# Second attention of a two-layer graph network: one ratio, later evictions, a halving sum

**Profiler page.** The page is one execution under the profiler, slowest core; times in us unless marked ns, Lnnn a source line. Parts: engine busy times, 40 slices in busy tenths (PEclk is TensorE's granted clock), DMA queues, the critical chain, the costliest instruction groups (busy, mean ns, idle before and its releaser), DMA issues. The chain is left out here.

```text
span 4478.7 us, 151198 instructions
## 1 busy us (share of the span) xinstructions
PE 3800.9 (85%) x64084; PEld 3042.8 (68%) x64084; DVE 3934.2 (88%) x4261; ACT 2778.0 (62%) x3290; POOL 2344.2 (52%) x1014
## 2 busy tenths in 40 slices
PE   8889788888888888888888876667599889898986
PEld 4555566666666666666666655556499889898986
DVE  5666799999999999999999988999589889888986
ACT  3333466666666666666666652222498888888885
POOL 1111598999999999999999994444000000000000
PEclk9999899999999999999999997888799999999998
DMA  6776322121221221211212204444311221222111
GB/s 215 227 230 218 83 56 47 43 57 32 57 57 33 57 49 41 56 41 48 57 32 57 56 11 145 138 144 133 130 53 42 85 85 59 71 77 85 59 68 59
DMA packets 296722, 368.77 MB, mean 82 GB/s; under 512 B 89952, under 2 KB 257248, under 8 KB 290016
## 3 DMA queue, kind: packets, MB, share of 16 engines
q1 hardware_dynamic: 296160, 359.78, 27.0%
HBM read 222.63 MB, written 137.10 MB: 80 GB/s over the span
## 5 line engine op out<-in xcount | busy, mean ns | idle before, releaser
L645 ACT ACTIVATE attend_probs<-attend_probs,const_exp_bias 128x1024 f32<-128x1024 f32 x1024 | 1178.1, 1151 | 631.3 <-DVE attend_probs L678 626.2
L678 DVE SCALAR_TENSOR_TENSOR attend_probs<-attend_s_ps,layer_clip_mask 128x1024 f32<-128x1024 f32 x1024 | 1207.7, 1206 | 101.0 <-PE attend_s_ps L594 100.4
L1410 PE MATMUL attend_acc<-attend_product,attend_positive 128*128 128x65 bf16 x8192 | 1079.9, 195 | 97.0 <-DVE attend_negative L1495 78.7
L1410 PE MATMUL attend_acc<-attend_low,attend_positive 128*128 128x65 f16 x8192 | 1079.2, 195 | 32.9 <-issue 32.9
L1410 PE MATMUL attend_acc<-attend_product,attend_negative 128*128 128x65 bf16 x8192 | 1080.2, 195 | 5.0 <-issue 5.0
L1410 PE MATMUL attend_acc<-attend_low,attend_negative 128*128 128x65 f16 x8192 | 1080.5, 195 | 1.6 <-issue 1.5
L1442 ACT ACTIVATE attend_sign<-attend_src_row,attend_factors 128x2048 int8<-128x2048 f32 x512 | 989.3, 1990 | 131.2 <-DVE attend_positive L1490 116.1
L594 PE MATMUL attend_s_ps<-attend_q_high,attend_k_split 128*128 128x512 f16 x2048 | 801.2, 391 | 274.3 <-DVE attend_probs L678 206.7
L688 DVE TENSOR_TENSOR attend_rest<-attend_probs 128x1024 f16<-128x1024 f32 x512 | 946.3, 1848 | 0.0
L1410 PEld LDWEIGHTS attend_acc<-attend_product,attend_positive 128*128 128x128 fp8e4 x8192 | 803.9, 98 | 105.4 <-issue 103.5
L1410 PEld LDWEIGHTS attend_acc<-attend_low,attend_positive 128*128 128x128 fp8e4 x8192 | 799.1, 98 | 34.7 <-issue 34.7
(11 more groups left out here) (121 smaller groups left out, 7125.7 us busy)
## 6 DMA issues: line engine op xcount, KB each, us to landing
attend_src_row<-src_rows SPq DMA_DIRECT2D x32, 1024.0 KB, 4.9
v_split<-project_v_out SPq DMA_DIRECT2D x32, 520.0 KB, 3.0
v_whole<-project_v_sum SPq DMA_DIRECT2D x32, 520.0 KB, 4.7
attend_values<-v_split SPq DMA_DIRECT2D x32, 520.0 KB, 6.9
attend_whole<-v_whole SPq DMA_DIRECT2D x32, 520.0 KB, 8.5
v_ones<-finish_v SPq DMA_DIRECT2D x16, 1040.0 KB, 7.3
attend_values<-v_ones SPq DMA_DIRECT2D x32, 520.0 KB, 3.4
project_x_in<-in_x SPq DMA_DIRECT2D x32, 512.0 KB, 5.8
```

Of the source, the lines that this page charges most:

```text
L645: nc.scalar.activation(probs[u % P_RING][:], probs[u % P_RING][:], ACT.Exp, bias=c.exp_bias[:], scale=SCALE).then_inc(probs_ready, 1)
L678: nc.vector.scalar_tensor_tensor(out=probs[u % P_RING][:], in0=s_ps[u % S_RING][:], scalar=-RAW_CLIP, in1=c.clip_mask[:, KT * j:KT * (j + ...
L1410: mm = nc.tensor.matmul(to[:, side * DV:(side + 1) * DV], matrices[side][:, j2, cols], part[:, side, j, :], start=first, stop=False, skip_ ...
```

**Timings so far.**

- time, median of 3 runs: 4479.65 us (4476.94 to 4481.85)
- the profiled execution: 4480.75 us, span 4478.7 us
- second attention, first to last main matmul: 3221.3 to 4443.4 us
- its matmuls, line 1410: 32,768
- TensorE busy from 3530 to 3680 us: 134.54 us of 150
- VectorE busy there: 132.38 us of 150
- ScalarE busy there: 127.92 us of 150
- granted TensorE clock there: 0.97 of full speed

**Task.**

```python
q = (h @ W).reshape(B, N, H, D)
e = e_src[:, :, None, :] + e_dst[:, None, :, :]
e = jnp.where(e >= 0, e, 0.2 * e)
e = jnp.where(adj > 0, e, NEG_INF)
attn = softmax(e, axis=2)
h_prime = einsum('bijh,bjhd->bihd', attn, q)
x = layernorm(x + elu(h_prime))
```

**Modification.** Only the positive side keeps its plain sum; the negative side is multiplied by one ratio exp(-0.8 max(s, 0)) per target, with s the target's sum with the largest source term, and both are divided by the same denominator. An eviction becomes two instructions per bank (scale the negative half, add the positive half), and the separate addition over the head goes. The totals are added to the positive half alone. Evictions, inversion and division move from units 0, 1 and 2 of the next head to units 2, 3 and 4. The upper halves of the products are copied into a packed tile of their own instead of being read with a stride from the float32 products, of which there is now one buffer. The total is taken by four halving additions instead of one reduction. The batch work and the two exponentials of the ELU move to later units.

```diff
-FACTORS = 5
+FACTORS = 4
-TARGET = 3
+RATIO = 3
...
-            nc.vector.tensor_scalar(small[:], total[:], SLOPE, None, ALU.mult).then_inc(dve_step, 1)
-            dve.wait_ge(dve_step, 2)
-            nc.vector.tensor_tensor(largest[:], total[:], small[:], ALU.max).then_inc(dve_step, 1)
-            dve.wait_ge(dve_step, 3)
-            nc.vector.tensor_tensor(exponents[:, 0], total[:], largest[:], ALU.subtract)
-            nc.vector.tensor_tensor(exponents[:, 1], small[:], largest[:], ALU.subtract).then_inc(exponents_ready, 1)
+            nc.vector.tensor_scalar(above[:], total[:], 0.0, None, ALU.max).then_inc(exponents_ready, 1)
...
+    EVICT_AT = G_RING - 2
...
-                            for part in (high, low[i]):
+                            for part in (high[i], low[i]):
...
-                            mm = nc.tensor.matmul(to, c.no_edge[:, cols].bitcast(F8), sums[i][:].rearrange("p s d -> p (s d)"),
+                            mm = nc.tensor.matmul(to[:, 0:DV], c.no_edge[:, cols].bitcast(F8), totals[i][:],
...
-        EXP_AFTER = (UNITS - 2, UNITS - 1)
+        EXP_AFTER = (UNITS, UNITS + 2)
...
+            def take_high(b, h):
+                dve.wait_ge(prep_step, PREP_STEPS * (H * b + h) + 2)
+                nc.vector.tensor_copy(high[h % 2][:], product[:]).then_inc(prep_step, 1)
...
+            def add_values(b, h, level):
+                width = TH >> level
+                if level == 0:
+                    pairs = values[h % 2][:, 0:width, :], values[h % 2][:, width:2 * width, :]
+                else:
+                    dve.wait_ge(prep_step, PREP_STEPS * (H * b + h) + 4 + level)
+                    pairs = total[:, 0:width, :], total[:, width:2 * width, :]
+                nc.vector.tensor_tensor(total[:, 0:width, :], *pairs, ALU.add).then_inc(prep_step, 1)
...
-                factor = factors[h][:, TARGET:TARGET + 2, tiles].rearrange("p s t -> p t s")
-                nc.vector.tensor_tensor(scaled[i][:, tiles], acc[(BANKS * h + k) % PSUM_BANKS][:, 0:count],
-                                        factor.unsqueeze(3).to_broadcast([P, count, 2, DV]), ALU.mult
-                                        ).then_inc(banks_evicted, 1)
-
-            def add_sums(b, h):
-                i = h % 2
-                dve.wait_ge(banks_evicted, PSUM_BANKS + BANKS * (H * b + h + 1))
-                nc.vector.tensor_tensor(scaled[i][:, :, 0], scaled[i][:, :, 0], scaled[i][:, :, 1], ALU.add
-                                        ).then_inc(group_added, 1)
+                factor = factors[h][:, RATIO, tiles].unsqueeze(2).to_broadcast([P, count, DV])
+                nc.vector.tensor_tensor(sums[i][:, tiles], acc[(BANKS * h + k) % PSUM_BANKS][:, 0:count, 1], factor,
+                                        ALU.mult).then_inc(negatives_scaled, 1)
+
+            def add_bank(b, h, k):
+                i = h % 2
+                dve.wait_ge(negatives_scaled, BANKS * (H * b + h) + k + 1)
+                tiles = bank_tiles(k)
+                nc.vector.tensor_tensor(sums[i][:, tiles],
+                                        acc[(BANKS * h + k) % PSUM_BANKS][:, 0:tiles.stop - tiles.start, 0],
+                                        sums[i][:, tiles], ALU.add).then_inc(banks_evicted, 1)
...
             def finish_head(b, h, q):
 
-                if q == 0:
+                if q == EVICT_AT:
                     for k in range(BANKS):
-                        evict(b, h, k)
-                elif q == 1:
-                    add_sums(b, h)
+                        scale_bank(b, h, k)
+                        if k > 0:
+                            add_bank(b, h, k - 1)
+                    add_bank(b, h, BANKS - 1)
+                elif q == EVICT_AT + 1:
                     invert(b, h)
-                elif q == 2:
+                elif q == EVICT_AT + 2:
                     divide(b, h)
 
             def prepare_head(b, h, q):
 
-                if q == 2:
-                    multiply(b, h, 0)
-                elif q == 3:
-                    multiply(b, h, 1)
-                elif q == 4:
+                if q in (1, 2):
+                    multiply(b, h, q - 1)
+                elif q == EVICT_AT + 1:
+                    take_high(b, h)
+                elif q == EVICT_AT + 2:
                     take_low(b, h)
-                elif q == 5:
-                    add_values(b, h)
-                elif q >= 6:
-                    split_total(b, h, q - 6)
+                elif q == UNITS - 2:
+                    add_values(b, h, 0)
+                    add_values(b, h, 1)
+                elif q == UNITS - 1:
+                    for level in range(2, LEVELS):
+                        add_values(b, h, level)
+                    for part in range(2):
+                        split_total(b, h, part)
 
             def finish_batch(b, h, q):
 
-                if h == 0 and q == UNITS - 2:
-                    add_x1(b, 0)
-                elif h == 0 and q == UNITS - 1:
-                    add_positive(b, 0)
-                elif h == 1 and q == 0:
+                at = UNITS * h + q - UNITS
+                if at in (1, 2):
+                    (add_x1, add_positive)[at - 1](b, 0)
+                elif at == 4:
                     add_x1(b, 1)
-                elif h == 1 and q == 1:
                     add_positive(b, 1)
-                elif h == 1 and 3 <= q < 7:
-                    take_stats(b, (q - 3) // 2, (q - 3) % 2)
-                elif h == 2 and q in (1, 2):
-                    take_moments(b, q - 1)
-                elif h == 2 and q == 4:
+                elif 6 <= at < 10:
+                    take_stats(b, (at - 6) // 2, at % 2)
+                elif at == 10:
+                    for k in range(2):
+                        take_moments(b, k)
+                elif at == 12:
                     for k in range(2):
                         take_shift(b, k)
```

More of the change, by code:

```diff
@@ L1128, in prepare_layer1 @@
         total = sb("s_plus", [P, B, H, NT], F32)
-        small = sb("s_small", [P, B, H, NT], F32)
-        largest = sb("m", [P, B, H, NT], F32)
-        exponents = sb("exponents", [P, 2, B, H, NT], F32)
+        above = sb("s_above", [P, B, H, NT], F32)
         factors = sb("factors", [P, B, H, FACTORS, NT], F32)
@@ L1161, in _ @@
             hold(sp, negated, 1, sp_held)
-            hold(sp, exp_ready, 4, sp_held)
+            hold(sp, exp_ready, 3, sp_held)
             for b in range(B):
@@ L1195, in _ @@
             for k, source, scale, bias in ((0, d[:], 1.0, c.source_bias[:]), (1, d[:], SLOPE, c.source_bias[:]),
-                                           (TARGET, exponents[:, 0], 1.0, 0.0),
-                                           (TARGET + 1, exponents[:, 1], 1.0, 0.0)):
+                                           (RATIO, above[:], SLOPE - 1.0, 0.0)):
                 nc.scalar.activation(factors[:, :, :, k, :].rearrange("p b h t -> p (b h) t"),
@@ L1255, in attend_layer1 @@
     WORDS = N // 4
-    PREP_STEPS = 5
+    LEVELS = NT.bit_length() - 1
+    PREP_STEPS = 5 + LEVELS
     assert BODY_UNITS % S_RING == 0 and BODY_UNITS % G_RING == 0 and H * BANKS % PSUM_BANKS == 0 and B > 2
@@ L1262, in attend_layer1 @@
         values = [sb(f"values{i}", [P, NT, DV], F32) for i in range(2)]
-        product = [sb(f"product{i}", [P, 2, NT, DV], F32) for i in range(2)]
+        product = sb("product", [P, 2, NT, DV], F32)
+        high = [sb(f"high{i}", [P, 2, NT, DV], BF16) for i in range(2)]
         low = [sb(f"low{i}", [P, 2, NT, DV], F16) for i in range(2)]
-        total = sb("total", [P, DV], F32)
-        total_high = [sb(f"total_high{i}", [P, 2, DV], BF16) for i in range(2)]
-        total_low = [sb(f"total_low{i}", [P, 2, DV], F16) for i in range(2)]
+        total = sb("total", [P, TH, DV], F32)
+        total_high = [sb(f"total_high{i}", [P, DV], BF16) for i in range(2)]
+        total_low = [sb(f"total_low{i}", [P, DV], F16) for i in range(2)]
         sign = [sb(f"sign{i}", [P, PAIR, N], I8) for i in range(S_RING)]
@@ L1270, in attend_layer1 @@
         negative = [sb(f"negative{i}", [P, PAIR, N], I8) for i in range(G_RING)]
-        scaled = [sb(f"scaled{i}", [P, NT, 2, DV], F32) for i in range(2)]
+        sums = [sb(f"sums{i}", [P, NT, DV], F32) for i in range(2)]
         inverse = sb("inverse", [P, NT], F32)
@@ L1294, in attend_layer1 @@
         banks_evicted = sem("banks_evicted")
-        group_added = sem("group_added")
+        negatives_scaled = sem("negatives_scaled")
         inverse_ready = sem("inverse_ready")
@@ L1397, in unit @@
                 matrices = (positive[u % G_RING][:].bitcast(F8), negative[u % G_RING][:].bitcast(F8))
-                high = product[i][:].bitcast(BF16)[:, :, :, 1::2]
                 for t in range(NT):
@@ L1417, in unit @@
                         ends = t == NT - 1 or t % BANK_T == BANK_T - 1
-                        for part, sums in enumerate((total_high, total_low)):
```

(52 more changed lines are left out.)

**Effect.** New time over old: 1.0135, so slower.

The changed kernel takes 4539.09 us (median of 4 runs, 4534.93 to 4543.98) against 4478.3 us before: a ratio of 1.0135, 95% interval 1.0117 to 1.0152, 61 us slower. Its profiled execution took 4534.93 us with a span of 4532.9 us; its second attention ran from 3222.5 to 4498.5 us, 1276 us against 1222. So the whole difference lies in that stage.

The account below looks back on a forecast made before the run. TensorE and VectorE together pace the second attention. Per batch, 19 us of stalls against 11, less 3 us of shorter matmuls: 4 to 5 us, 37 over eight, less about 3 in preparation: 4512 us, range 4465 to 4546.

Parts of the forecast that it names:

- The stall at each head's end: Second attention, head boundaries: TensorE stalls about 2.9 us per head, about 2 us more where the positive part's addition precedes evictions.
- The batch work: Second attention: VectorE's shifted work for a whole batch falls due around the next head boundary as before; no separate size.
- The sum of stalls: Second attention, per batch: 19 us of TensorE stalls against 11 before.
- The step that failed in size: Total matmuls over 65 columns instead of 130 fall from about 55 to 31 ns: 0.8 us per head, 26 us over 32.
- The 3 us of the preparation: Preparation, outside the eight batches' sum: about 3 us saved.
- The strongest way to the other side: VectorE carries 3.3 us per head into batch work, halving TensorE's matrix waits: about 4440 us; chance of faster 0.20.

**Why the prediction was right in direction and short in size.**

**The main cause.** The move of the evictions to unit 2 of the next head made the kernel slower: with the evictions alone put back to unit 1, and all else of the change kept, it took 4464.8 us instead of 4539.1, and TensorE's waits for evicted banks fell from 113.2 to 6.3 us. Unit 2 is one unit too late. Ahead of the evictions there stand a product, moved to unit 1 by the change, and a positive matrix that overwrites the ring buffer of the old head's last unit. Both wait for TensorE to end that head, so VectorE can't reach the evictions sooner, while TensorE has only two free banks, six tiles of work. At unit 1 nothing ahead of the evictions waits so long, and VectorE reaches them in time.

**The stall at each head's end** was forecast as about 2.9 us: one product, two matrices and the first bank, less 1.5 us in the free banks. The trace shows 2.87 us at such an end. About 2 us more were forecast where the addition of the positive part stands ahead of the evictions; the trace shows 5.06 us there. The parts hold too: with the products alone moved behind the evictions the kernel took 4515.1 us; with late evictions as the only change to the kernel before, 4510.1 us.

**The batch work** was said to fall due around the next boundary as before. It does not: the longest waits of all, 7.2 us, stand at the end of the second head, because statistics and moments now come just ahead of the evictions, after four long jobs in the middle of the head. In the first batch, which has no such work behind it, the wait at that end is 2.6 us. With the batch work alone put back the kernel took 4519.0 us; the wait at the second head's end fell to 3.0 us, but the one at the first head's end grew from 5.1 to 7.9.

**The sum of stalls**, 19 us per batch against 11, is 64 us more over eight batches. The starts of the matmuls give 193.2 us of stalls against 127.6: 65.6 us more, 24 per batch against 16. The difference held, in part by luck. A stall of 2.9 us was counted at each of four ends, and 2 us once, 13.6 per batch; the rest of the 19 was not itemised. The trace shows 5.1, 7.2 and 2.9 us at three ends, 15.2 in all, and no wait for a bank at the fourth: there TensorE pauses 3.4 to 4.1 us before its first matmul, in the kernel before too.

**The step that failed in size** is the matmul time. Totals over 65 columns instead of 130 were to save 26 us, and a lower clock was put at nothing. The totals saved what was forecast: from one start to the next it is 32.6 ns on average instead of 57.0, 25 us over 1,024. But 2,359 main matmuls ran at half clock instead of 1,040, at 54.5 ns instead of 30.4, which costs about 32 us; 1,338 of the 2,359 stand in the first units of the second, third and fourth heads, behind the waits for banks, where the kernel before had none. From 3230 to 4430 us the granted clock was 0.93 of full speed against 0.98. A gain that the prediction did not have takes back about 18 us: at full clock main matmuls start 30.4 ns apart instead of 31.0. All five kernels here with the packed upper halves show it and the two without do not, but no run changed these halves alone, so the cause is not shown. Together the matmul time of the stage went down by only 11.8 us (1094.6 to 1082.8). In the kernel before with only the evictions late, the matmuls are the same as before and took 13.3 us more. The 3 us of the preparation can't be seen: the first matmul came at 3222.5 us against 3221.3, and in the other kernels at 3216.8 to 3225.6. So 65.6 less 11.8 gives the 54 us between the two profiled executions; the medians differ by 61.

**The strongest way to the other side** was that VectorE, freed of 3.3 us of waiting per head, would carry its lead into the batch work, and half of TensorE's waits for matrices would go: about 4440 us. Those waits did go in the changed kernel, from 35.9 to 5.1 us inside the batches, but TensorE stood at the banks instead. VectorE's freed wait turned up at once in another place: it waits 128.4 us (40.4 before) for ring buffers at its positive matrices and 32.0 us at the products. The lead is bounded by four buffers, and the evictions stood at that bound. With the evictions one unit earlier the kernel took 4464.8 us, 14 us below before, but not by this way: its stalls are 142.2 us against 127.6, and the gain is that its matmuls took 29.8 us less. Its waits for matrices inside the batches are 42.0 us, because four long jobs now stand in one gap.

**What stays open** is how the 61 us divide exactly. Undone one by one, the late evictions, the product ahead of them and the batch work give 74, 24 and 20 us back, but they act on the same stalls and don't add up. In the traces the stage itself became 69.0, 14.6 and 7.4 us shorter; part of the rest lies ahead of it, where these edits change nothing.

**What to carry to other kernels.**

Work that frees a buffer for another engine can be moved later only as far as nothing ahead of it waits for that engine to finish with something else; count the ring's depth and find the first instruction that would stand still, and put the work just ahead of it. A long wait of an engine that runs ahead is slack: taking it away moves it to the next full ring. When work for a whole batch is spread over the gaps, keep it out of the gap ahead of such a release, and don't pack several long jobs into one gap (four of them, 8 us, cost 5.8 us of waiting in a batch when the evictions stood at unit 0 or at unit 1). When a stall is priced, price the matmuls behind it too: here they cost about 32 us beside 65.6 us of stalls.

**What the runs showed of the hardware that was not expected.**

The stalls cost more than their length. Around the wait of 7.2 us of the changed kernel, in stretches of 4 us (busy time of each engine with its instructions, then the granted clock, DMA share and GB/s):

```profile
3608.00:3612.00 4.00, 4.00 (x137) 4.00 (x133) 3.97 (x9) 3.97 (x3) 0.00 (x0) 1.00 0.48 147
3612.00:3616.00 4.00, 1.82 (x55) 1.60 (x51) 4.00 (x8) 4.00 (x3) 0.00 (x0) 1.00 0.02 4
3616.00:3620.00 4.00, 0.00 (x0) 0.00 (x0) 4.00 (x19) 3.38 (x3) 0.24 (x2) 0.55 0.00 0
3620.00:3624.00 4.00, 2.95 (x55) 2.98 (x56) 4.00 (x15) 1.84 (x1) 3.43 (x3) 0.50 0.24 53
3624.00:3628.00 4.00, 4.00 (x98) 4.00 (x96) 2.46 (x4) 1.02 (x1) 0.00 (x0) 0.67 0.52 213
3628.00:3632.00 4.00, 4.00 (x138) 4.00 (x135) 3.24 (x5) 0.98 (x1) 0.00 (x0) 1.00 0.02 4
```

TensorE stopped at 3613.62; the granted clock then fell to half, from 2.4 to 1.2 GHz, and came back to full only at 3626.6, 5.6 us after the matmuls had resumed at 3621.05. Four microseconds hold 98 matmuls there instead of 138. Over most of the stage, before:

```profile
3230.00:4430.00 1200.00, 1092.13 (x33223) 1080.45 (x33218) 1062.93 (x1235) 1040.23 (x628) 45.60 (x28) 0.98 0.21 68
```

and in the changed kernel:

```profile
3230.00:4430.00 1200.00, 1028.04 (x31578) 1018.97 (x31575) 1017.18 (x1458) 1002.43 (x597) 24.26 (x28) 0.93 0.20 65
```

Behind each of the 14 waits of 5 to 7 us for a bank, 51 to 109 main matmuls ran at half clock; behind the wait of 2.87 us at 3658.86 the clock stayed at full. So a longer wait of TensorE is paid again in the matmuls behind it, and what a shorter matmul saves can vanish in it. About 5 us of idle time in short pieces was not paid again: in the second heads of the kernel before, five waits of 0.4 to 1.7 us for matrices left no matmul at half clock, while with the evictions at unit 1 one wait of 5.8 us in their place was followed by 53 to 111.

The copy of 2,080 float32 values to bfloat16 took 1.18 us, half of the 2.32 us of the subtraction over as many elements. The Trainium skill (VectorE: DVE Perf Modes, The perf-mode tier table) gives a float32 copy within SBUF twice the rate of an operation on two tensors; the trace agrees.
